# Identity transposes on TensorE ahead of three stages and inside the FFN

### What is the reference?

```python
x = x + tanh(g_xattn[0]) * L0_xattn(ctx, layernorm(x), ...)   # perceiver attention, 8 heads of 128
x = x + tanh(g_ffn[0])   * L0_ffn(layernorm(x), ...)          # MoE: 64 experts, top 8, and 2 shared
x = x + tanh(g_xattn[1]) * L1_xattn(layernorm(x), ctx, ...)   # causal cross attention, 16 heads of 16
x = x + tanh(g_ffn[1])   * L1_ffn(layernorm(x), ...)
# L1_ffn, with act_quant (a scale per token) and weight_quant:
h = bit_linear(x, w1)              # xq @ wq.T
h = depthwise_conv1d(h, conv_w, conv_b)
h = silu(h)
return bit_linear(h, w2)
```

### What was edited?

Five calls of `spin` are added to TensorE's program. Three stand at the start of a stage, ahead of the token transposes; two stand in the FFN, one behind the hidden products and one behind the spreading of the scale. The second FFN bank index is bank 0; the call in front of it waits until the convolution has read that bank.

```diff
         @block.tensor                    # moe_stage
         def _(pe):
+            spin(pe, ps[:, ROUTE, :], ident, 24)
             turn_tokens(pe, ps, z, ident, z_ready, x_turned)
...
         @block.tensor                    # cross_stage
         def _(pe):
+            spin(pe, ps[:, WO, :], ident, 22)
             turn_tokens(pe, ps, z, ident, z_ready, x_turned)
...
-        MX, SCALE = 4, 5
+        MX, SCALE, SPIN = 4, 5, 7
...
         @block.tensor                    # ffn_stage
         def _(pe):
+            spin(pe, ps[:, SPIN, :], ident, 38)
             turn_tokens(pe, ps, z, ident, xq_made, x_turned)
...
                 last.then_inc(hid_done, 1)
+            pe.wait_ge(conv_done, HB - DEEP + 1)
+            spin(pe, ps[:, 0, :], ident, 50)
             pe.wait_ge(mx_done, HB + 1)
             for t in range(TILES):
                 last = pe.transpose(ps[:, MX, t * P:(t + 1) * P], mx[:, t * P:(t + 1) * P], ident[:, :])
...
             last.then_inc(sc_spread, 1)
+            spin(pe, ps[:, 0, :], ident, 36)
             for b in ORDER:
```

### Where does the old version spend its time?

How to read it: one execution, slowest core, us unless ns; L and a number is a source line. 1 busy time by engine, 2 the same in 40 slices (tenths; PEclk the granted TensorE clock), 3 DMA queues, 4 the chain that set the end, 5 groups by cost and what they waited for, 6 DMA issues and landing times. The chain is left out here.

```text
span 545.0 us, 9039 instructions; the slowest of 8 cores (537.6 to 545.0 us)
## 1 busy us (share of the span) xinstructions
PE 470.1 (86%) x3397; PEld 438.3 (80%) x3397; DVE 337.3 (62%) x735; ACT 290.4 (53%) x572; POOL 134.0 (25%) x236
## 2 busy tenths in 40 slices
PE   6998899999999999999848799899999579962824
PEld 6796799999999999999847798899999468742712
DVE  3723766667777666677665714546655657757766
ACT  2624554555555555554426656556688357724742
POOL 0502111220203121010115547337932020000002
PEclk9879999999999999999977999999999879995756
DMA  7500033001010100000025226895561000000001
GB/s 195 171 25 2 1 126 107 1 5 46 0 30 2 29 2 11 1 10 3 1 72 174 105 74 187 222 268 157 161 189 40 1 1 1 1 1 0 2 0 39
DMA packets 13809, 33.51 MB, mean 61 GB/s; under 512 B 1837, under 2 KB 5895, under 8 KB 12103
## 3 DMA queue, kind: packets, MB, share of 16 engines
q1 hardware_dynamic: 12896, 32.14, 19.9%
q10 hardware_dynamic: 871, 0.81, 0.6%
HBM read 32.28 MB, written 0.66 MB: 60 GB/s over the span
## 5 line engine op out<-in xcount | busy, mean ns | idle before, releaser
L433 POOL COPY x_p<-x_p 128x26 f32<-128x26 f32 x64 | 11.1, 206 | 185.2 <-ACT x_p L531 185.2
L500 ACT ACTIVATE x_pth<-x_ps 128x512 fp32r<-128x512 f32 (+1 forms) x96 | 47.0, 527 | 18.0 <-PE x_ps L799 17.5
L637 DVE TENSOR_TENSOR x_ptl<-x_ps,x_pth 128x512 fp32r<-128x512 f32 (+1 forms) x96 | 50.1, 550 | 9.0 <-ACT x_pth L500 8.8
L1279 PE MATMUL moe_ps<-moe_xh,moe_wh 128*128 128x258 f32 x160 | 46.9, 293 | 7.3 <-DVE moe_gl L1239 6.0
L1239 DVE TENSOR_TENSOR moe_gl<-moe_ps,moe_gh 128x514 fp32r<-128x514 f32 x40 | 27.6, 693 | 36.3 <-ACT moe_gh L1162 36.3
L799 PE MATMUL x_ps<-all_ident,x_p 128*128 128x128 f32 x320 | 45.9, 274 | 1.9 <-DVE all_wraw L710 1.1
L695 DVE TENSOR_SCALAR_CACHE_REDUCE x_p<-x_ps 128x1182 f32<-128x1182 f32 x32 | 44.3, 1385 | 3.4 <-PE x_ps L811 2.3
L1295 PE MATMUL moe_ps<-moe_gl,moe_wh 128*128 128x256 f32 (+1 forms) x160 | 45.9, 287 | 0.0
L1295 PE MATMUL moe_ps<-moe_gh,moe_wh 128*128 128x256 f32 (+1 forms) x160 | 45.7, 286 | 0.1
L1295 PE MATMUL moe_ps<-moe_gh,moe_wl 128*128 128x256 f32 (+1 forms) x160 | 45.8, 286 | 0.0
L1279 PE MATMUL moe_ps<-moe_xl,moe_wh 128*128 128x258 f32 x160 | 45.7, 286 | 0.0
(11 more groups left out here) (397 smaller groups left out, 1459.2 us busy)
## 6 DMA issues: line engine op xcount, KB each, us to landing
moe_gate<-moe_cw_rows SPq DMA_DIRECT2D x64, 128.5 KB, 5.5
all_wraw<-in_wmoe SPq DMA_DIRECT2D x5, 1024.0 KB, 6.1
moe_raw<-in_wmoe SPq DMA_DIRECT2D x5, 1024.0 KB, 6.2
x_early<-in_wf SPq DMA_DIRECT2D x1, 2048.0 KB, 13.6
x_raw_kq<-in_wkq SPq DMA_DIRECT2D x7, 256.0 KB, 2.9
x_early<-in_xc SPq DMA_DIRECT2D x1, 1562.0 KB, 9.7
all_wraw<-in_wq SPq DMA_DIRECT2D x1, 1024.0 KB, 13.2
x_raw_v<-in_wv SPq DMA_DIRECT2D x4, 256.0 KB, 5.4
```

The lines of the kernel that those rows point to most:

```text
L500: act.activation(turn_dst(pth, x, lo, hi), turn_src(x, g), ACT.Copy).then_inc(hi_done, 1)
L637: last = dve.tensor_tensor(turn_dst(ptl, x, lo, mid), turn_src(x, g)[:, 0:mid - lo, :], turn_dst(pth, x, lo, mid).bitcast(F32), ALU.subtract)
L1279: last = pe.matmul(out, w[:, s, cut], x[:, k, cols], start=(i == 0), stop=(i == 3 * KT - 1))
```

### How long did it take before?

| what | value |
|---|---|
| time, median of 3 runs | 546.78 us (545.49 to 547.41) |
| time of the profiled execution | 547.18 us |
| its span on the slowest core, core 5 | 545.0 us |
| spans of the 8 cores | 537.6 to 545.0 us |
| TensorE busy, share of the span | 470.1 us, 86% |
| VectorE busy, share of the span | 337.3 us, 62% |
| ScalarE busy, share of the span | 290.4 us, 53% |
| mean granted clock of TensorE, core 5 | 0.920 |

### What was predicted before the run?

It took the kernel as bound by a chain through all engines at stage starts and in the last 45 us, TensorE at half clock. Gains of 8.1 us together, less 1.3, gave 6.8: 540.0 us, range 535.0 to 544.5.

### What happened to the run time?

Change in run time: -1.0%.

The changed kernel took 541.17 us (median of four executions) against 546.75 us before; ratio 0.9899, 95% interval 0.9875 to 0.9923. The profiled execution took 541.68 us, its slowest core, core 0, 539.5 us; the mean granted clock of that core is 0.956, against 0.929 on the same core before.

A forecast was written before the change was run, and what follows sets the result against it.

The forecast's parts named there:

- The last products: FFN's end: full clock on the last 25 matmuls (4.66 us) would give 2.3 us; VectorE's rounding limits it to 1.2 us.
- The cross attention: Cross attention: the query products run at clock 0.50 until 440.6; a gain of 1.5 us was taken.
- The FFN's token transposes and first products: FFN start: token transposes (1.98 us) and first 24 matmuls (5.34 us) about halve, less VectorE's follow-up: 3.0 us gained.
- The cost of such falls: Whole kernel: the clock may fall again in 1 to 2 us gaps behind the transposes; 1.3 us taken off.
- The maxima's transposes and the scale broadcast: Inside the FFN: these two steps (2.09 us) were to give 1.4 us.
- The MoE: MoE start: first matmuls run at 0.50 until 294; 1.0 us taken, as operand splitting also holds them.
- the cost: All five runs: at 0.16 us per transpose, 24, 22, 38, 50, 36 take about 3.9, 3.6, 6.2, 8.2, 5.9 us.
- The step that said that the transposes fit their waits: All five places: the runs fit TensorE's idle stretches of about 4.2, 4.0, 7.1, 8.1 and 5.6 us, the last two narrowly.

### Why was the prediction right, and where it was off?

The prediction was 540.0 us, within 535.0 to 544.5, and 541.17 us was measured. The main cause of the measured gain is the one it named: work that TensorE does on the critical chain at half clock (granted clock 0.50, 1.2 GHz) is done at full clock (1.00, 2.4 GHz) once TensorE is kept busy during the wait ahead of it. By medians over the eight cores the cross attention shortened by 1.6 us (64.74 to 63.16) and the FFN by 2.7 us (41.5 to 38.8). With equally many transposes of two rows each in the same places, the clock stayed at 0.50, no stage was shorter, and the kernel took 545.4 us, which its interval does not tell from before (mean span of the cores 540.6 against 541.0 us). With only the three runs ahead of the stages it took 542.05 us, with only the two inside the FFN 544.26 us: both parts pay.

The Trainium skill, page "TensorE: Matmul & The Clock Gate", section "What's actually happening", says that "the default state is throttled, and activity releases the throttle". By that, the trace agrees: the mean granted clock of core 0 went from 0.929 to 0.956.

Term by term, with the gain that was forecast in brackets, by medians over the cores:

- **The last products** (a gain of 1.2 us, limited by VectorE's rounding): right. 5.8 to 4.7 us, 1.1 us. Of 25 products for 4.66 us on the chain of the slowest core, 13 for 1.61 us are left, behind the rounding.
- **The cross attention** (1.5 us): right on the median, 1.6 us, but the mean is 1.1 us, and the cores differ widely. Cores 0, 3 and 4 took 65.5 to 65.9 us, longer than before: their 22 transposes ran in 2.6 us, and their clock fell at the query products and again some 10 us later. Cores 1 and 5, where the 22 took 4.1 us and the clock then held, took 61.9 us.
- **The FFN's token transposes and first products** (3.0 us): this step missed in size. It came to 1.4 us (24.46 to 23.04). The transposes did gain (3.5 to 2.8 us until the first product), but around the first product the clock fell on all eight cores. The cost of such falls had been taken as 1.3 us for the whole kernel; here alone it was 1.5 us. With the waits filled (58 transposes in place of 38, and 8 more between the token transposes and the products) the clock stayed at 1.00 and the same stretch took 21.52 us, 2.9 us less than before.
- **The maxima's transposes and the scale broadcast** (1.4 us): missed, 0.3 us. The broadcast still took 2.09 us on the slowest core: the 50 transposes ahead had ended about 2 us before the maxima came, and the clock fell again at about 521 us. On core 6, the only one whose clock held there, the two steps together took 1.3 us less than before, so the size was right where the clock was.
- **The MoE** (1.0 us): 0.4 us by this pair of executions (143.1 to 142.7), but one pair does not settle it. The same MoE program ran in all three kernels that have the transposes ahead of the stages, and took 142.7, 142.8 and 141.5 us; in the three without them, or with two-row ones, it took 143.1, 143.6 and 143.8 us, by the means of the three 1.2 us more. Against this stands a late start: on cores 0 and 2 the 24 transposes overshot, and the token transposes began 0.9 us later. A new wait held the gain down: TensorE now waited 1.7 to 3.8 us on every core for GpSimd's split of the weights (L1128) behind the first hidden products, where before three cores waited 0.9 to 1.4 us for it and the others not at all. The faster clock ran into a wait that half clock had mostly hidden.

View: waits of TensorE, core 0, 284 to 306 us (who waits, for whom: us in total, times, longest), after:

```profile
PE moe_ps L1280 <- POOL moe_wl L1128: 3.3, 1, 3.3
PE moe_ps L1280 <- DVE moe_xl L1197: 1.5, 1, 1.5
```

and before:

```profile
PE moe_ps L1279 <- DVE moe_xl L1197: 1.3, 1, 1.3
```

One step lies under most of these misses, that of the cost: an identity transpose was priced at 0.16 us, the mean of 50 that ran partly at half and partly at full clock. It is about 0.21 us at half clock and 0.11 us at full. So the runs that met a clock still at 1.00 were too short: the 38 in the FFN took 4.3 us on six of the eight cores, for a wait of 7.1 us, and left 2.75 us of it empty; the 50 took 5.7 us on seven cores and left about 2 us. Those that met half clock were too long: in the MoE the 24 ran from 283.1 to 288.2 us on core 0, all at half clock, and the token transposes, otherwise 3.6 us behind the layer norm's last statistics, began 4.5 us behind them. The step that said that the transposes fit their waits therefore failed in both directions.

How much of a wait has to be filled no run settles. On cores 3 and 6 the 38 took 5.8 and 6.0 us and left only 1.3 and 1.1 us, and the clock still fell at the products. On one core of the kernel with only the three runs ahead they took 6.8 us and left 0.26 us, and there it held, with the 1.35 us wait for the split left empty. The kernel that held it on all eight cores left 0.57 us and filled most of the second wait too.

The Trainium skill, page "TensorE: Matmul & The Clock Gate", section "HAM oscillation — how this bites in real kernels", describes a kernel whose waits of 3 to 5 us between bursts of matmuls let the clock fall each time. Here it fell behind shorter waits: it was 1.00 at 496 to 498 us and 0.51 at 498 to 500 us on core 5, behind an empty wait of 2.75 us and within one of 1.35 us.

The terms measured add to 4.8 us (0.4 + 1.6 + 1.4 + 0.3 + 1.1), against 6.8 us predicted, 5.6 us in the times of the slowest core and 5.2 us in the mean span of the eight cores (541.0 to 535.8 us). That the total came as near as it did is partly luck: two terms fell short by 2.7 us together, and the 1.3 us taken off for falls of the clock made up for half of that. The slowest core, and why it is slowest, changes: before it was core 5, whose MoE took 147.6 us where the others took 142.2 to 144.2. The unchanged first stage also ended 1.2 us later in the profiled execution after (mean of the cores), 0.2 us earlier with only the runs ahead, and 0.9 us later with only those inside: it varies by about as much as one term. So what each term adds is not settled closer than to about 1 us.

### What carries over to other kernels?

Filler work on TensorE can pay where TensorE waits, its granted clock falls to 0.50, and the work behind the wait is on the critical chain; read the gain from that chain, since the next engine takes over soon (with the first products at full clock the FFN became 2.3 us shorter, from 21.0 to 18.7 us, and with the last 25, which took 4.66 us at half clock, 1.1 us shorter). Size the filler by time at the clock that it will meet, up to the moment the real work can start, and look for a second, shorter wait ahead of the first product: a fixed count is half as long when the clock is still high (38 transposes took 4.3 us here, and 6.8 us where they met half clock), and the gap then left can lose the clock. Check afterwards, core by core, the clock of the stretch that was to gain, for the filler may run at full clock and the work behind it not.

### What did the hardware show that was not expected?

- The clock fell late, and the work behind the waits paid for it. On core 5 TensorE's waits were at 493.1 to 495.9 and 497.3 to 498.7 us. The clock was at 1.00 through the first, through the token transposes and into the second, fell at 498.0 us, and was back at 504.8 us, some 6 us after the first product (on three cores; on the other five 3 to 4 us after it). On the three cores the stretch from the first product to the maxima's transposes took 21.2 to 21.3 us, on the five 20.0 to 20.3 us, and with the clock held 18.7 us.
- The two-row transposes did not raise the clock. Thirty-six of them in a row took 4.0 us, from 524.75 us on core 5, and the clock stayed at 0.50 there.
- The cores of one program do not share a phase: in one execution the same 22 transposes took 2.6 us on five cores and 4.1 to 4.9 us on three, and the cross attention behind them took 61.9 to 65.9 us, where before seven of eight cores agreed within 0.3 us.
